# Inverting the 16x16 diagonal blocks of a gated delta rule by joining blocks of 4 to 8 and 8 to 16 on VectorE

## The chip, the cores and the metric

The kernel runs on one core of a Trainium2 chip. The metric is the device time of one execution in microseconds (us); the engines are TensorE (PE), VectorE (DVE), ScalarE (ACT), GpSimd (POOL) and the queue of SyncE (SP), which issues the DMAs.

## The reference

A layer of two parts: a gated delta rule attention (16 key heads, 32 value heads, 2 sequences of 512 tokens, width 256) and a mixture of 8 experts with a shared expert. Only the attention matters here. After a projection, a causal convolution over 4 taps and SiLU, the delta rule goes in chunks, and in each chunk a unit lower triangular matrix is inverted:

```python
decay = jnp.tril(jnp.exp(jnp.tril(dg)))
M = -jnp.tril(jnp.einsum('bhnik,bhnjk->bhnij', k_beta, k) * decay, k=-1)
T = solve_triangular(eye - M, jnp.broadcast_to(eye, M.shape), lower=True)
v_new = T @ v_beta
...
vn = v_i - kcd_i @ state
out = inter + attn @ vn
state = state * jnp.exp(g_last) + (k_i * jnp.exp(g_last - g_i)).T @ vn
```

The reference takes chunks of 64 tokens; the kernel takes chunks of 128, which gives the same result, so that it inverts 128x128 matrices.

## The kernel before

The work is a loop over the 16 key heads. A head has 8 units (2 sequences x 4 chunks of 128 tokens) and 2 value heads, hence M = 16 matrices of 128x128 to invert. Each engine has its own hand-ordered program, `body(n)`, in which the serial part of head n (the inverse's larger merges, the recurrence over 4 chunks in `recur`, the output) is interleaved with the preparation of heads n+1 and n+2 (projections, convolution, Gram matrices, the start of the next inverse). Semaphores tie the engines together; nothing is scheduled by a tool. One body lasts some 80 us, and there are 16 of them; the first 15 prepare a next head.

The inverse of a head goes like this. `n_of` on VectorE makes the 16 matrices in `nmat`. `blocks_out` on SP copies their 8 x 16 diagonal blocks of 16x16 through memory into `nblk`, in which each of the 128 partitions holds one whole block as 16 rows of 16 values. `invert_blocks` on VectorE (lines 1229 to 1255) inverts all 128 blocks at once, in `ublk`. `blocks_back` on SP brings the inverses back, and TensorE joins them to 32, 64 and 128 (`merge16`, `merge32`, `merge64`).

`invert_blocks` goes column by column. For column i it multiplies the i x i part that is done by the new column of `nblk` (L1242, into the scratch `prod`) and sums the products (L1245, into column i of `ublk`); each waits for the one before:

```python
pv = prod[:, 0:i * i].rearrange("p (c j) -> p c j", c=i)
ds.did(d.tensor_tensor(pv, ublk[:, 0:i, 0:i], nblk[:, 0:i, i].unsqueeze(1).to_broadcast([P, i, i]), ALU.mult))
ds.wait()
t = d.tensor_reduce(ublk[:, 0:i, i], pv, AX.X, ALU.add)
```

Column 1 is a copy (L1238); at the end `ublk` is copied transposed into `tblk` (L1255), and SP waits for that copy. The first operand is read along its rows, the second down a column of `nblk`, with a step of 16 values (64 bytes).

For the first head the whole of it runs at once, ahead of the loop. For head n+1 it is cut in five parts that stand in `body(n)` on VectorE in the gaps of the recurrence, where VectorE would wait for TensorE: columns 1 to 5 in `recur(n, 1)`, 6 to 8 in `recur(n, 2)`, 9 to 10 and 11 to 12 in `recur(n, 3)`, and 13 to 15 with the copy behind `recur(n, 3)`. In each chunk the order on VectorE is w_ (L1279), vd (L1292, not in chunk 3), gz (L1194), the part of the inverse, Xm (L1304, the chunk's output), st (L1317, the new state, not in chunk 3).

What stands around it on the other engines:

- GpSimd gates the outputs of two chunks at a time (`gate`, L522, two instructions), then masks the next decays (`mask_rows`, L465, one large instruction), takes the reciprocal root of the sums of squares (L510, L513), and scales the outputs by it (L528, two instructions). `gate(n, 1)` waits for the Xm of chunk 3.
- ScalarE squares the gated outputs (L1003); VectorE sums the squares in `out_sums` (L1329, tile ss_out), and GpSimd's L510 waits for those sums.
- TensorE transposes the scaled outputs (L763) and multiplies by Wo (L777), in two halves; between the halves stands one projection (L671). Then it transposes v of the next head (L693), ScalarE copies it (L935), and GpSimd scales it (L496).
- Behind the last `out_sums` VectorE goes on with the convolutions of head n+2 (L1178), the sums of the output (`accumulate`, L1339) and SiLU (L1188).

Of the kernel before, what the change touches and what calls it, by code (L numbers as in the profile page):

```python
# [34 lines left out]
ALU = mybir.AluOpType  # L35
ACT = mybir.ActivationFunctionType
AX = mybir.AxisListType

P = 128
# [9 lines left out]
BLK = 16  # L49
# [16 lines left out]

PRO_NORM, PRO_ABS, PRO_G, PRO_DVE = 2, 10, 14, 20
PRO_POOL, PRO_ACT = 3 + 3 + E + 8 + 4 + 1, 6
CONV_STEPS, BASE_STEPS = 2 * 8, 2 * BLK - 4

GROUPS = (0, 2, 1, 3)
MASKED = -1e30
# [49 lines left out]
def build(nc, x_in, w_qkvz, w_ba, conv_w, a_log, dt_bias, norm_w, w_out, router_w, w_gate, w_up, w_down,  # L122
# [4 lines left out]
    with ExitStack() as ctx:  # L127
        def sb(name, shape):
            return ctx.enter_context(nc.sbuf_tensor(name, shape, F32))
# [55 lines left out]
        nblk = sb("nblk", [P, BLK, BLK])  # L185
        ublk = sb("ublk", [P, BLK, BLK])
        tblk = sb("tblk", [P, BLK, BLK])
        prod = sb("prod", [P, BLK * BLK])
        Xm = sb("Xm", [P, M, P])
        U1 = sb("U1", [P, M, P])  # L190
        T1 = sb("T1", [P, M, P])
# [23 lines left out]
        def lin_x():  # L215
# [3 lines left out]
        logits, probs, first, second = (rest[:, i * UNITS * E:(i + 1) * UNITS * E]  # L219
                                        .rearrange("p (u e) -> p u e", u=UNITS) for i in range(4))  # L220
# [883 lines left out]
        def _(d):  # L1104
# [66 lines left out]
            def conv(h, j):  # L1171

                d.wait_ge(s["tap_done"], h * 8 + j + 1)
                ds = Steps(d, s["conv_step"], h * CONV_STEPS + 2 * j)
                for back in range(1, TAPS):
                    if back > 1:
                        ds.wait()
                    t = d.scalar_tensor_tensor(y_of(h, j)[:, back:], ring_a[j % 4][:, 0:S - back],  # L1178
                                               tap_of(TAPS - 1 - back, h, j), y_of(h, j)[:, back:], ALU.mult, ALU.add)
                    if back < TAPS - 1:  # L1180
                        ds.did(t)
                    else:
                        t.then_inc(drained_a[j % 4], 1)

            def silu(h, j):

                d.wait_ge(s["tanh_done"], h * 8 + j + 1)
                d.scalar_tensor_tensor(y_of(h, j), th[:, j % 2], 1.0, y_of(h, j), ALU.add, ALU.mult  # L1188
                                       ).then_inc(s["act_done"], 1)
# [26 lines left out]
            def a_of(h, parity):  # L1216
                for g in range(4):
                    times_decays(g, attn[parity], 0).then_inc(drained_a[g], 1)
# [7 lines left out]
                                        dec[:, ms], ALU.mult)  # L1226
                return t

            def invert_blocks(h, lo=1, hi=BLK):

                ds = Steps(d, s["base_step"], h * BASE_STEPS + (2 * lo - 3 if lo > 1 else 0))
                if lo == 1:
                    d.wait_ge(s["raw_loaded"], (h + 1) * 16)
                else:
                    ds.wait()
                for i in range(lo, hi):
                    if i == 1:
                        ds.did(d.tensor_copy(ublk[:, 0:1, 1], nblk[:, 0:1, 1]))  # L1238
                        ds.wait()
                        continue  # L1240
                    pv = prod[:, 0:i * i].rearrange("p (c j) -> p c j", c=i)
                    ds.did(d.tensor_tensor(pv, ublk[:, 0:i, 0:i],  # L1242
                                           nblk[:, 0:i, i].unsqueeze(1).to_broadcast([P, i, i]), ALU.mult))
                    ds.wait()
                    t = d.tensor_reduce(ublk[:, 0:i, i], pv, AX.X, ALU.add)  # L1245
                    if i < BLK - 1:
                        ds.did(t)
                        if i < hi - 1:
                            ds.wait()
                    else:  # L1250
                        t.then_inc(s["base_done"], 1)
                if hi == BLK:
                    assert 2 * lo - 3 + ds.k == BASE_STEPS or lo == 1, ds.k
                    d.wait_ge(s["base_done"], h * 2 + 1)
                    d.tensor_copy(tblk[:].rearrange("p i c -> p c i"), ublk[:]).then_inc(s["base_done"], 1)  # L1255

            def merge32_t(n):

                d.wait_ge(s["u16_done"], n + 1)
                d.transpose(T64[0:96, :, 0:32], U32[0:96]).then_inc(s["t32_done"], 1)  # L1260
                d.transpose(T64[32:64, :, 32:64], U32[32:64])

            def merge32_top(n):

                d.wait_ge(s["u32_filled"], n + 1)
# [75 lines left out]
            def body(n, parity, more, most):  # L1341
                if more:
                    conv(n + 1, 4)
                    conv(n + 1, 5)
                merge32_t(n)
                if more:
                    conv(n + 1, 6)
                    conv(n + 1, 7)
                    silu(n + 1, 4)
                    silu(n + 1, 5)  # L1350
                merge32_top(n)
                if more:
                    square_sums(n + 1)
                    n_of(n + 1)
                    a_of(n + 1, 1 - parity)
                    silu(n + 1, 6)
                    silu(n + 1, 7)
                invert = [lambda lo=lo, hi=hi: invert_blocks(n + 1, lo, hi)
                          for lo, hi in ((1, 6), (6, 9), (9, 11), (11, 13), (13, BLK))] if more else [lambda: None] * 5
                recur(n, 0, ())  # L1360
                z_gate(n, 0)
                recur(n, 1, (lambda: z_gate(n, 1), invert[0]))
                z_gate(n, 2)
                recur(n, 2, (lambda: z_gate(n, 3), invert[1]))
                out_sums(n, 0)
                out_sums(n, 1)
                recur(n, 3, invert[2:4])
                invert[4]()
                out_sums(n, 2)
                out_sums(n, 3)  # L1370
                if most:
                    conv(n + 2, 0)
                    conv(n + 2, 1)
                accumulate(n, 0)
                if most:
                    conv(n + 2, 2)
                    conv(n + 2, 3)
                    silu(n + 2, 0)
                    silu(n + 2, 1)
                accumulate(n, 1)  # L1380
                if most:
                    silu(n + 2, 2)
                    silu(n + 2, 3)
# [10 lines left out]
            conv(1, 1)  # L1394
            silu(1, 0)
            silu(1, 1)
            invert_blocks(0)
            conv(1, 2)
            conv(1, 3)
            silu(1, 2)  # L1400
# [10 lines left out]
            t = d.tensor_copy(comb[:, :, E:FT], ones[:, 0:UNITS * 2].rearrange("p (u e) -> p u e", e=2))  # L1411
# [130 lines left out]
```

## Time and profile before

| | us |
|---|---|
| median of 3 runs (lowest to highest) | 1530.76 (1530.27 to 1533.31) |
| the profiled execution's own time | 1530.3 |
| its span, first to last instruction | 1528.6 |
| PE busy | 1264.4 (83%) |
| DVE busy | 1176.3 (77%) |
| ACT busy | 619.7 (41%) |
| POOL busy | 451.6 (30%) |
| products of the inverse, DVE L1242, 224 instructions | 133.2 |
| sums of the inverse, DVE L1245, 224 instructions | 55.3 |

The shares of busy time say that two engines are nearly full, and not which of them ends each stretch. That is read from the chain of waits, which follows the work back from the last instruction, and from the order of instructions in time within one body. A duration in the trace begins when the engine takes up an instruction, so that it holds also the time in which the instruction stands still inside the engine.

### The profile page before, as it was taken

Reading aid. Unit: us, or ns where it says so; the run is one execution under the profiler, and the core shown is the slowest. Engines: PE = TensorE matmul, PEld = TensorE weight load, DVE = VectorE, ACT = ScalarE, POOL = GpSimd, SP = SyncE. Lnnn points to the kernel's source line nnn. Section 1 sums busy time; section 2 is a strip of 40 time slices with the busy share of each in tenths; the row PEclk is TensorE's granted clock in tenths of the full one; section 3 lists DMA queues with packets and bytes.
Section 4 is the critical chain, followed back from the end, with each engine's and each line's share of the span. In section 5 each row is a group of like instructions: output and inputs, shape, how many; then the busy total and the mean of one; then the engine's idle time right before and its main releaser. Section 6 shows DMA issues by size and latency. Waiting matters only on the chain.

```text
span 1528.6 us, 30056 instructions
## 1 busy us (share of the span) xinstructions
PE 1264.4 (83%) x11768; PEld 943.3 (62%) x11768; DVE 1176.3 (77%) x2456; ACT 619.7 (41%) x1406; POOL 451.6 (30%) x344
## 2 busy tenths in 40 slices
PE   3648888897979798989888888888888988774995
PEld 2326666675757575757576766666666666663563
DVE  4676888788897979796979797978887888155556
ACT  1415544445354545453535353545444443230110
POOL 2122424233324233332424151424242422130000
PEclk8767989798989889897989897989898989695998
DMA  1121111111111111111121211111111110120110
GB/s 35 51 50 40 47 33 48 32 49 35 42 42 42 41 42 41 43 41 42 34 50 34 49 34 46 25 34 44 31 49 32 49 28 15 27 69 1 31 31 28
DMA packets 189676, 58.68 MB, mean 38 GB/s; under 512 B 124673, under 2 KB 189441, under 8 KB 189537
## 3 DMA queue, kind: packets, MB, share of 16 engines
q1 hardware_dynamic: 189536, 56.77, 15.7%
q8 instruction: 95, 1.56, 0.4%
q14 instruction: 45, 0.36, 0.1%
HBM read 45.06 MB, written 7.47 MB: 34 GB/s over the span
## 4 chain that ended last, share of the span: by engine, by line
PE 48%; DVE 40%; ACT 4%; POOL 3%; issue 3%; DMA 1%; POOLq 0%; DVEq 0%; ACTq 0%
DVE yv L1178 9%; DVE prod L1242 8%; PE bank L682 7%; PE bank L702 6%; PE bank L777 5%; PE bank L850 5%; DVE yqk L1188 4%; PE bank L657 4%; PE bank L716 4%; PE bank L733 4%; DVE yqk L1178 3%; DVE ublk L1245 3%; DVE ss_out L1329 2%; PE bank L744 2%; PE bank L654 2%
## 5 line engine op out<-in xcount | busy, mean ns | idle before, releaser
L522 POOL TENSOR_TENSOR Xm<-Xm,gz 128x512 f32<-128x512 f32 x64 | 85.9, 1352 | 313.9 <-DVE Xm L1304 309.0
L1178 DVE SCALAR_TENSOR_TENSOR yqk<-bank,convT,yqk 128x511 f32<-128x511 f32 (+2 forms) x192 | 140.7, 746 | 14.9 <-ACT yqk L898 10.4
L1178 DVE SCALAR_TENSOR_TENSOR yv<-bank,convT,yv 128x511 f32<-128x511 f32 (+2 forms) x192 | 140.7, 746 | 11.2 <-ACT yv L898 6.5
L777 PE MATMUL bank<-Wo,T 128*128 128x256 f32 x512 | 140.3, 435 | 7.6 <-ACT T L1012 6.1
L1242 DVE TENSOR_TENSOR prod<-ublk,nblk 128x4 f32<-128x4 f32 (+6 forms) x224 | 133.2, 595 | 6.2
L671 PE MATMUL bank<-xnT,Wqk 128*128 128x512 f32 x256 | 124.5, 614 | 13.1 <-DMA Wqk<-L_attn_W_qkvz_dram 7.6
L777 PEld LDWEIGHTS bank<-Wo,T 128*128 128x128 f32 x512 | 110.3, 221 | 31.9 <-issue 9.9
L671 PE MATMUL bank<-xnT,Wv 128*128 128x512 f32 x256 | 123.5, 616 | 0.3 <-DVE yqk L1178 0.2
L682 PE MATMUL bank<-Wz,xnT 128*128 128x256 f32 x512 | 122.0, 381 | 0.0
L1225 DVE TENSOR_TENSOR nmat<-bank,dec 128x256 f32<-128x256 f32 x128 | 48.1, 418 | 72.0 <-POOL dec L479 53.1
L682 PEld LDWEIGHTS bank<-Wz,xnT 128*128 128x128 f32 x512 | 95.6, 192 | 11.8
L496 POOL TENSOR_TENSOR v<-v,k_norm 128x2048 f32<-128x2048 f32 x16 | 57.6, 3602 | 149.8 <-ACT v L935 149.8
L716 PE MATMUL bank<-st,yqk 128*128 128x256 f32 x384 | 92.3, 383 | 6.6 <-DVE st L1317 6.6
L1188 DVE SCALAR_TENSOR_TENSOR yqk<-th,yqk 128x512 f32<-128x512 f32 x64 | 85.9, 1377 | 11.4 <-ACT th L905 11.2
L702 PE MATMUL bank<-yqk 128*128 128x256 f32 x256 | 92.1, 537 | 2.6 <-ACT ktok L924 2.6
L716 PEld LDWEIGHTS bank<-st,yqk 128*128 128x128 f32 x384 | 70.3, 190 | 29.3 <-DVE Xm L1304 17.8
L763 PE MATMUL bank<-ident,Xm 128*128 128x128 f32 x256 | 42.4, 304 | 55.0 <-POOL Xm L528 54.8
L476 POOL TENSOR_TENSOR src_scale<-scal,k_inv 128x16 f32<-128x16 f32 x16 | 3.5, 217 | 283.2 <-DVE k_inv L1208 283.2
L1279 DVE SCALAR_TENSOR_TENSOR w_<-bank,scal,v 128x128 f32<-128x128 f32 x192 | 53.9, 343 | 42.0 <-PE bank L716 42.0
L913 ACT ACTIVATE th<-bank 128x512 f32<-128x512 f32 x64 | 38.1, 596 | 111.3 <-PE bank L682 111.3
L702 PEld LDWEIGHTS bank<-yqk 128*128 128x128 f32 x256 | 70.6, 283 | 19.9 <-ACT ktok L924 3.0
L984 ACT ACTIVATE qs<-bank,scal 128x128 f32<-128x128 f32 x192 | 54.7, 368 | 66.4 <-PE bank L716 66.4
(177 smaller groups left out, 2671.2 us busy)
## 6 DMA issues: line engine op xcount, KB each, us to landing
dec<-decay_rows SPq DMA_DIRECT2D x32, 512.0 KB, 5.4
Wqk<-L_attn_W_qkvz_dram SPq DMA_DIRECT2D x16, 256.0 KB, 2.9
Wv<-L_attn_W_qkvz_dram SPq DMA_DIRECT2D x16, 256.0 KB, 6.1
Wz<-L_attn_W_qkvz_dram SPq DMA_DIRECT2D x16, 256.0 KB, 2.9
Wo<-L_attn_W_out_dram SPq DMA_DIRECT2D x16, 256.0 KB, 3.2
U<-U SPq DMA_DIRECT2D x64, 64.0 KB, 2.3
attn<-_attn_hidden_states_dram SPq DMA_DIRECT2D x2, 1024.0 KB, 5.6
raw_blocks<-nmat SPq DMA_DIRECT2D x128, 16.0 KB, 1.7
```

The source lines that it names most:

```text
L522: po.tensor_tensor(core[:, ms], core[:, ms], gz[:, ms], ALU.mult).then_inc(s["x_gated"], 1)
L657: mm = pe.matmul(ring_b[g][64:P, cs], nmat[0:64, m, 64:P], T64[0:64, m], start=True, stop=True)
L671: mm = pe.matmul(ring_a[j % 4][:], w[:, k], xnT[:, k, b * S:(b + 1) * S], start=(k == 0), stop=(k == KT - 1))
L682: mm = pe.matmul(ring_a[g][:, i * 256:(i + 1) * 256], xnT[:, k, u * P:(u + 1) * P], Wz[:, k], start=(k == 0), stop=(k == KT - 1))
L702: mm = pe.matmul(ring_a[g][:, i * 256:(i + 1) * 256], by_channel(h, 1, u), by_channel(h, slice(0, 2), u), start=True, stop=True)
L716: mm = pe.matmul(ring_b[j % 4][:, b * 256:(b + 1) * 256], by_channel(n, 1 - x_, u), st[:, b], start=True, stop=True)
L733: mm = pe.matmul(ring_b[j % 4][:, r * D:(r + 1) * D], U2[:, u * R + r], rhs, start=True, stop=True)
L777: mm = pe.matmul(ring_b[OUTJ[k] % 4][:, i * 256:(i + 1) * 256], xT[:, 4 * g + 2 * i + r], Wo[:, r], start=(r == 0), stop=(r == R - 1))
L850: mm = pe.matmul(bank[2 * b + x_][:], w[:, k], xnT[:, k, b * S:(b + 1) * S], start=(k == 0), stop=(k == KT - 1))
L1178: t = d.scalar_tensor_tensor(y_of(h, j)[:, back:], ring_a[j % 4][:, 0:S - back], tap_of(TAPS - 1 - back, h, j), y_of(h, j)[:, back:], ALU. ...
L1188: d.scalar_tensor_tensor(y_of(h, j), th[:, j % 2], 1.0, y_of(h, j), ALU.add, ALU.mult).then_inc(s["act_done"], 1)
L1242: ds.did(d.tensor_tensor(pv, ublk[:, 0:i, 0:i], nblk[:, 0:i, i].unsqueeze(1).to_broadcast([P, i, i]), ALU.mult))
```

## The change

The blocks of 16 are inverted by joining. `invert_small` inverts the four 4x4 blocks on the diagonal of each 16x16 block column by column as before, all four in one instruction (a copy, and two pairs of product and sum). `invert_merge` then joins two inverted blocks of a size to one of twice the size: x = n01 u11, then u01 = u00 x, each as one product over all (r, c, k) and one sum over k. For blocks of 4 there are two pairs of blocks, with an instruction each; for blocks of 8 there is one pair and products of 512 values. The copy into `tblk` is left as it was, and is a part of its own (`finish`). The five parts stand in the body at the same five places. What is computed is the same.

```diff
-CONV_STEPS, BASE_STEPS = 2 * 8, 2 * BLK - 4
+CONV_STEPS, BASE_STEPS = 2 * 8, 12
...
-        prod = sb("prod", [P, BLK * BLK])
+        prod = sb("prod", [P, 512])
+        xblk = sb("xblk", [P, 64])
...
+            def diagonal_blocks(t, size, count, row=0, col=0):
+                return bass.AP(t[:].tensor, t[:].offset + row * BLK + col,
+                               ap=[list(t[:].ap[0]), [(BLK + 1) * (BLK // count), count], [BLK, size], [1, size]])
+            def invert_small(h, ds):
+                d.wait_ge(s["raw_loaded"], (h + 1) * 16)
+                n_, u_ = (diagonal_blocks(t, 4, 4) for t in (nblk, ublk))
+                ds.did(d.tensor_copy(u_[:, :, 0, 1:2], n_[:, :, 0, 1:2]))
+                for i in (2, 3):
+                    pv = prod[:, 0:4 * i * i].rearrange("p (b c j) -> p b c j", b=4, c=i)
+                    ds.wait()
+                    ds.did(d.tensor_tensor(pv, u_[:, :, 0:i, 0:i],
+                                           n_[:, :, 0:i, i].unsqueeze(2).to_broadcast([P, 4, i, i]), ALU.mult))
+                    ds.wait()
+                    ds.did(d.tensor_reduce(u_[:, :, 0:i, i], pv, AX.X, ALU.add))
+            def invert_merge(ds, size, second, last=None):
+                pairs = BLK // (2 * size)
...
+                x = xblk[:, 0:pairs * size * size].rearrange("p (b r c) -> p b r c", b=pairs, r=size)
+                pv = prod[:, 0:pairs * size ** 3].rearrange("p (b r c k) -> p b r c k", b=pairs, r=size, c=size)
+                left, right, dst = (u00, x, u01) if second else (n01, u11, x)
+                shape = [P, size, size, size]
+                ds.wait()
+                for b in range(pairs):
+                    t = d.tensor_tensor(pv[:, b], left[:, b].unsqueeze(2).to_broadcast(shape),
+                                        right[:, b].rearrange("p k c -> p c k").unsqueeze(1).to_broadcast(shape),
+                                        ALU.mult)
+                ds.did(t)
+                ds.wait()
+                for b in range(pairs):
+                    t = d.tensor_reduce(dst[:, b], pv[:, b], AX.X, ALU.add)
...
+                def middle():
+                    invert_merge(ds, 4, False)
+                    invert_merge(ds, 4, True)
+                return [lambda: invert_small(h, ds), middle, lambda: invert_merge(ds, 8, False),
+                        lambda: invert_merge(ds, 8, True, True), finish]
```

A head's inverse has 30 instructions before and 18 now, with about as many products (1239 before, 1332 now).

The order of VectorE's instructions in the first body, in chunk 2, from gz of the third group (L1194 before, L1195 now) to the chunk's output Xm. Before:

```order
L1194 SCALAR_TENSOR_TENSOR gz<-th,bank 128x512
L1242 TENSOR_TENSOR prod<-ublk,nblk 128x36
L1245 TENSOR_REDUCE ublk<-prod 128x6
L1242 TENSOR_TENSOR prod<-ublk,nblk 128x49
L1245 TENSOR_REDUCE ublk<-prod 128x7
L1242 TENSOR_TENSOR prod<-ublk,nblk 128x64
L1245 TENSOR_REDUCE ublk<-prod 128x8
L1304 TENSOR_TENSOR Xm<-qs,bank 128x256 x2
```

And in the changed kernel:

```order
L1195 SCALAR_TENSOR_TENSOR gz<-th,bank 128x512
L1261 TENSOR_TENSOR prod<-nblk,ublk 128x64 x2
L1267 TENSOR_REDUCE xblk<-prod 128x16 x2
L1261 TENSOR_TENSOR prod<-ublk,xblk 128x64 x2
L1267 TENSOR_REDUCE ublk<-prod 128x4x4 x2
L1335 TENSOR_TENSOR Xm<-qs,bank 128x256 x2
```

Three columns gave way to the join of 4 to 8, eight instructions for six, two by two without a wait between them.

The same engine in chunk 3, from w_ to Xm. Before:

```order
L1279 SCALAR_TENSOR_TENSOR w_<-bank,scal,v 128x128 x4
L1242 TENSOR_TENSOR prod<-ublk,nblk 128x81
L1245 TENSOR_REDUCE ublk<-prod 128x9
L1242 TENSOR_TENSOR prod<-ublk,nblk 128x100
L1245 TENSOR_REDUCE ublk<-prod 128x10
L1242 TENSOR_TENSOR prod<-ublk,nblk 128x121
L1245 TENSOR_REDUCE ublk<-prod 128x11
L1242 TENSOR_TENSOR prod<-ublk,nblk 128x144
L1245 TENSOR_REDUCE ublk<-prod 128x12
L1304 TENSOR_TENSOR Xm<-qs,bank 128x256 x2
```

And in the changed kernel:

```order
L1310 SCALAR_TENSOR_TENSOR w_<-bank,scal,v 128x128 x4
L1261 TENSOR_TENSOR prod<-nblk,ublk 128x512
L1267 TENSOR_REDUCE xblk<-prod 128x64
L1261 TENSOR_TENSOR prod<-ublk,xblk 128x512
L1267 TENSOR_REDUCE ublk<-prod 128x8x8
L1335 TENSOR_TENSOR Xm<-qs,bank 128x256 x2
```

Eight instructions became four, with 512 products each in place of 81 to 144.

Behind chunk 3, up to the first convolution of head n+2. Before:

```order
L1304 TENSOR_TENSOR Xm<-qs,bank 128x256 x2
L1242 TENSOR_TENSOR prod<-ublk,nblk 128x169
L1245 TENSOR_REDUCE ublk<-prod 128x13
L1242 TENSOR_TENSOR prod<-ublk,nblk 128x196
L1245 TENSOR_REDUCE ublk<-prod 128x14
L1242 TENSOR_TENSOR prod<-ublk,nblk 128x225
L1245 TENSOR_REDUCE ublk<-prod 128x15
L1255 COPY tblk<-ublk 128x16x16
L1329 TENSOR_REDUCE ss_out<-sq 128x4 x2
L1178 SCALAR_TENSOR_TENSOR yqk<-bank,convT,yqk 128x511
```

And in the changed kernel:

```order
L1335 TENSOR_TENSOR Xm<-qs,bank 128x256 x2
L1280 COPY tblk<-ublk 128x16x16
L1360 TENSOR_REDUCE ss_out<-sq 128x4 x2
L1179 SCALAR_TENSOR_TENSOR yqk<-bank,convT,yqk 128x511
```

Six instructions are gone from between Xm and the copy. On the other engines the order is unchanged.

## Rows read from the trace of the kernel before

**Rows 1.** The page: chain that ended last, by engine and by line.

```profile
PE 48%; DVE 40%; ACT 4%; POOL 3%; issue 3%; DMA 1%; POOLq 0%; DVEq 0%; ACTq 0%
DVE yv L1178 9%; DVE prod L1242 8%; PE bank L682 7%; PE bank L702 6%; PE bank L777 5%; PE bank L850 5%; DVE yqk L1188 4%; PE bank L657 4%; PE bank L716 4%; PE bank L733 4%; DVE yqk L1178 3%; DVE ublk L1245 3%; DVE ss_out L1329 2%; PE bank L744 2%; PE bank L654 2%
```

**Rows 2.** Chain of waits in one body, 636 to 717 us: start, length, what.

```profile
639.36 1.73 PE bank L682 x8
...
645.00 1.88 DVE prod L1242
```

**Rows 3.** Timeline of DVE in that body: start, length, instruction.

```profile
644.92 1.95 DVE L1242 TENSOR_TENSOR prod<-ublk,nblk 128x36 f32<-128x36 f32 x1
...
648.09 0.74 DVE L1304 TENSOR_TENSOR Xm<-qs,bank 128x256 f32<-128x256 f32 x2
...
652.00 0.29 DVE L1242 TENSOR_TENSOR prod<-ublk,nblk 128x81 f32<-128x81 f32 x1
...
653.25 1.15 DVE L1242 TENSOR_TENSOR prod<-ublk,nblk 128x121 f32<-128x121 f32 x1
...
655.83 0.74 DVE L1304 TENSOR_TENSOR Xm<-qs,bank 128x256 f32<-128x256 f32 x2
...
660.43 0.39 DVE L1255 COPY tblk<-ublk 128x256 f32<-128x256 f32 x1
660.65 1.26 DVE L1329 TENSOR_REDUCE ss_out<-sq 128x4 f32<-128x512 f32 x2
```

**Rows 4.** Timeline of POOL in that body, with what ended its idle time.

```profile
639.46 1.27 POOL L522 TENSOR_TENSOR Xm<-Xm,gz 128x512 f32<-128x512 f32 x1 [16.91 <-DVE Xm L1304]
...
642.25 4.53 POOL L465 TENSOR_TENSOR dec<-dec,below 128x2048 f32<-128x2048 f32 x1
...
653.13 2.17 POOL L528 TENSOR_TENSOR Xm<-Xm,rr_out 128x512 f32<-128x512 f32 x2
656.70 2.86 POOL L522 TENSOR_TENSOR Xm<-Xm,gz 128x512 f32<-128x512 f32 x2 [1.40 <-DVE Xm L1304]
...
663.98 2.04 POOL L528 TENSOR_TENSOR Xm<-Xm,rr_out 128x512 f32<-128x512 f32 x2
```

**Rows 5.** Timeline of ACT in that body: the squares of the last gated group.

```profile
659.59 0.63 ACT L1003 ACTIVATE sq<-Xm 128x512 f32<-128x512 f32 x1 [0.86 <-POOL Xm L522]
```

**Rows 6.** Timeline of PE in that body: both halves of the output.

```profile
656.83 3.69 PE L777 MATMUL bank<-Wo,T 128*128 128x256 f32 x16 [0.43 <-ACT T L1012]
660.36 1.88 PE L671 MATMUL bank<-xnT,Wqk 128*128 128x512 f32 x4
665.17 0.63 PE L763 MATMUL bank<-ident,Xm 128*128 128x128 f32 x4 [2.93 <-POOL Xm L528]
...
667.05 4.91 PE L777 MATMUL bank<-Wo,T 128*128 128x256 f32 x16
```

**Rows 7.** Timeline of DVE ahead of the loop: the first head's inverse.

```profile
95.55 0.14 DVE L1238 COPY ublk<-nblk 128x1 f32<-128x1 f32 x1
...
96.12 4.43 DVE L1242 TENSOR_TENSOR prod<-ublk,nblk 128x9 f32<-128x9 f32 x1
...
102.65 0.27 DVE L1242 TENSOR_TENSOR prod<-ublk,nblk 128x64 f32<-128x64 f32 x1
102.94 0.22 DVE L1245 TENSOR_REDUCE ublk<-prod 128x8 f32<-128x64 f32 x1
...
107.71 0.54 DVE L1242 TENSOR_TENSOR prod<-ublk,nblk 128x225 f32<-128x225 f32 x1
...
108.94 4.51 DVE L1178 SCALAR_TENSOR_TENSOR yqk<-bank,convT,yqk 128x511 f32<-128x511 f32 x6
```

**Rows 8.** Groups of DVE by line: busy us, mean ns of one, idle before.

```profile
L1329 DVE TENSOR_REDUCE ss_out<-sq 128x4 f32<-128x512 f32 x64 | 40.5, 673 | 3.0 <-ACT sq L1003 3.0
L1472 DVE TENSOR_TENSOR yqk<-yqk,best 128x64 f32<-128x64 f32 x1 | 0.2, 225 | 0.0
```

**Rows 9.** Busy time by stretch: PE, PEld, DVE, ACT, POOL, then PEclk, DMA share, GB/s.

```profile
666.00:668.00 2.00, 1.83 (x6) 1.55 (x7) 2.00 (x4) 1.23 (x3) 0.02 (x1) 0.53 0.36 34
```

More of the change, by code:

```diff
@@ L1227, in times_decays @@
                 return t
[L1229 to L1233, printed above, removed]
-                else:
[L1235 to L1253, printed above, removed]
@@ new lines, in invert_merge @@
+            def invert_merge(ds, size, second, last=None):
+                pairs = BLK // (2 * size)
+                u00 = diagonal_blocks(ublk, size, pairs)
+                u11 = diagonal_blocks(ublk, size, pairs, size, size)
+                u01 = diagonal_blocks(ublk, size, pairs, 0, size)
+                n01 = diagonal_blocks(nblk, size, pairs, 0, size)
+                x = xblk[:, 0:pairs * size * size].rearrange("p (b r c) -> p b r c", b=pairs, r=size)
[11 more added lines that the diff above has]
+                    t = d.tensor_reduce(dst[:, b], pv[:, b], AX.X, ALU.add)
+                if last is None:
+                    ds.did(t)
+                else:
+                    t.then_inc(s["base_done"], 1)
@@ L1254, in invert_blocks, with finish @@
+            def invert_blocks(h):
+                ds = Steps(d, s["base_step"], h * BASE_STEPS)
+                def finish():
+                    assert ds.k == BASE_STEPS, ds.k
                     d.wait_ge(s["base_done"], h * 2 + 1)
                     d.tensor_copy(tblk[:].rearrange("p i c -> p c i"), ublk[:]).then_inc(s["base_done"], 1)
+                def middle():
[3 more added lines that the diff above has]
+                        lambda: invert_merge(ds, 8, True, True), finish]
@@ L1357, in body @@
                     silu(n + 1, 7)
-                invert = [lambda lo=lo, hi=hi: invert_blocks(n + 1, lo, hi)
-                          for lo, hi in ((1, 6), (6, 9), (9, 11), (11, 13), (13, BLK))] if more else [lambda: None] * 5
+                invert = invert_blocks(n + 1) if more else [lambda: None] * 5
                 recur(n, 0, ())
@@ L1396, in _ @@
             silu(1, 1)
-            invert_blocks(0)
+            for part in invert_blocks(0):
+                part()
             conv(1, 2)
```

## The prediction

> **What bounds the kernel now.** I read the chain of waits first, since busy shares of 83% and 77% don't say which engine ends a stretch. The chain lies 48% on PE and 40% on DVE, and the inverse alone holds 8% (products) and 3% (sums) of it [rows 1]. Work of DVE that could hide in PE's gaps is thus not all hidden. Where, is read from the chain inside one body: in chunk 1 it runs through PE (the z projection, L682), so the first part of the inverse there is covered; from the first product in chunk 2 on it runs through the inverse [rows 2].
>
> Next I laid the timelines of DVE and POOL beside each other. Some products take far longer than others of about their size: 36 values 1.95 us, 121 values 1.15 us [rows 3], 9 values 4.43 us [rows 7], while 64 values take 0.27 and 225 values 0.54 [rows 7]. The long ones end just behind an instruction of POOL: the product of 36 ends at 646.87, the mask on POOL at 646.78 [rows 3, 4]. So a DVE product with both operands in SBUF stands still while POOL runs a large operation on SBUF. Sums and copies don't show it. Both engines pay: POOL's two gates behind chunk 3 take 2.86 with products beside them [rows 4].
>
> Behind the last product stands a chain over four engines: sums of squares on DVE to 661.91, root and scaling on POOL, transposes on PE, which has idled 2.93 by then, and the second half of the output [rows 3, 4, 6]. What ends the sums earlier starts all of that earlier.
>
> **Prices.** Undisturbed products cost 0.27 at 64 values and 0.54 at 225 [rows 7], so 0.27/161 = 1.7 ns a value, and 0.54 + 287 x 1.7 ns = 1.03 at 512. These read one operand with a step of 64 bytes. Without such a step 64 values take 0.225 [rows 8]; with 1 ns a value, from sums of 64 and 512 at 0.22 and 0.673 [rows 7, 8], 512 would take 0.69. The first product of the join of 8 steps by 64 bytes again (`ublk`): 1.03. The second reads `xblk` with a step of 32 bytes, which no row shows: between 0.69 and 1.03. I take 1.03, since the stepped products are the same kind of instruction; at 0.69 the whole saving would be 0.34 larger 16 times, 5.4. A sum of 512 costs 0.68. A gap between dependent instructions is 0.03 (102.65 + 0.27 to 102.94 [rows 7]); of two without a wait between them I let the second start 0.08 before the first ends, an estimate from the two Xm that take 0.74 together [rows 3].
>
> The Trainium skill (SBUF — State Buffer, Door 1: The DMA port swizzle) says that SBUF is read in lines of 16 bytes and that each access that crosses to a new line pays. By that rule 32 bytes pay as 64 do; the row at 64 bytes agrees that a step costs. By the rule the sum below stands as it is; if 32 bytes were free, it would grow by those 5.4.
>
> **Chunk 1 (small blocks).** Five instructions for nine, in front of an Xm that waits for PE anyway: nothing. If that cover went, it would still be a gain, since the part is shorter.
>
> **Chunk 2 (join of 4 to 8).** The first product stands still until the mask ends, as now, and ends some 0.1 behind it. Left are a second product (0.19), two sums (0.36), two products (0.46), two sums (0.36) and three gaps: 1.46 after 646.87 against the 1.22 until Xm at 648.09 [rows 3]. Xm starts 0.08 before the last sum ends (above), and chunk 1's shorter part lets the gates and the mask end a little (0.1) sooner: 0.1 **lost**.
>
> **Chunk 3 (join of 8 to 16).** The first product starts at 652.00 [rows 3] and ends at 653.03, ahead of POOL's scaling at 653.13 [rows 4]; its sum ends at 653.75. The second product meets the first of the two scalings, which ends at 654.17 (half of 2.04 [rows 4]), and needs 0.90 from there (1.03 without the start that the wait hides): 655.07. Its sum ends at 655.78, and Xm starts at 655.70 instead of 655.83 [rows 3]: 0.13 **gained**. POOL's second scaling is pushed back to end at 656.1, before the gates need POOL.
>
> **Behind chunk 3.** Now: Xm ends at 656.57, the sums at 661.91 [rows 3], 5.34. Five of six products and sums are no longer there to hold POOL or DVE. Then: 0.13 to the first gate [rows 3, 4], two gates at 1.27 less overlap, 2.52 [rows 4]; the square 0.66 with its wake-up [rows 5]; one sum 0.67 + 0.06 [rows 8]. That is 4.04, a **gain of 1.30**. The copy into `tblk` (0.39) hides under the gates; if it too stood still behind a gate, it would still end before the squares are there. SP gets its inverse 4 us earlier, which nobody waits for.
>
> A body gains 1.30 + 0.13 - 0.1 = 1.33, and 15 bodies hold an inverse: 20.0.
>
> **The first head.** Now 95.55 to 108.94, 13.39, of which a product stands 4.43 under POOL's mask [rows 7]; the new second product of the small blocks meets the same mask, until 100.6. From there: a sum 0.23, the join of 4 1.76 (as above, with the first product), the join of 8 twice 1.77, the copy 0.23 until the convolution starts: 106.36. ACT, PE and DVE all continue from that convolution, so all of **2.6** counts.
>
> **PE's clock.** While PE waits 2.93 for the scaled outputs, its granted clock falls: 0.53 at 666 to 668 us [rows 9], between the levels 2.4 and 1.2 GHz, and the second half of the output takes 4.91 where the first takes 3.69 [rows 6]. The wait shrinks to about 1.5. Whether the clock still falls then, no row shows: 0 to 1.22 saved in each of 14 bodies (in the 15th PE waits longer), 0 to 17. The saving counts, because the transposes of v, their copies, POOL's scaling and SiLU come right behind. The new wait is half of the old one, so I expect that the clock stays up in about two of three bodies: 11.3.
>
> **Sum.** 20.0 + 2.6 + 11.3 = 33.9 from the profiled execution's 1530.3, which is 0.5 under the median: **1496.4**. Without the clock's part 1507.7; with all of it and a cheap second product 1530.3 - 22.6 - 17 - 5.4 = 1485.3.
>
> **The rivals.**
>
> *The clock falls as before.* PE still waits, and the chip may treat 1.5 as it treats 2.93. Everything else stands: 1507.7. For it: every second half is preceded by that wait. Against it: half the wait is gone. 0.30.
>
> *Products that cost more.* The new patterns have three free dimensions with two broadcasts; no row has that. At 2.3 ns a value the two large products add 0.61 and the small ones 0.13 to a body, so it gains 0.6; with the first head 11 in all, no clock saved: 1519. 0.08.
>
> *Covered after all.* If PE's projections or ACT's exponentials behind chunk 3 end last in place of the sums, only the first head's 2.6 remains: 1527.7, within what can be told from no change. Against it: PE stands idle 2.93 there [rows 6]. 0.06.
>
> *Slower: the two engines block each other with longer turns.* The 512-value products hold POOL's scalings back as POOL holds them. Up to 1.9 ns a value the first product ends before the scaling starts. Beyond, it delays it, the second product waits for that, and Xm and both gates follow: each ns a value costs a body 1.02 in the large products and 0.22 in the small. At 2.8 ns the body's 1.33 is used up; that is where it turns. At 3.4, each operand charged as the stepped one is, a body loses 0.7 and the first head gains 0.5: 1530.3 + 10.5 - 0.5 = 1540. For it: the 4.43 and 1.95 [rows 3, 7]. Against it: 1.7 ns held from 64 to 225 values. 0.06.
>
> The Trainium skill (SBUF — State Buffer, Who interferes with whom) has the rule behind this: a VectorE instruction with two SBUF inputs and a GpSimd one that reads SBUF exclude each other for the whole instruction, and whichever is issued first wins. The trace agrees (1.95 and 4.43 for tiny products). By that rule a longer product is a longer hold.
>
> **How the numbers follow.** Forecast 0.50, the clock as before 0.30, dearer products 0.08, covered 0.06, slower 0.06. A measurement here tells about 0.2% (3 us) from no change. Faster: 0.88; same 0.06; slower 0.06. The range takes in the forecast, the clock rival and the price of the second product: from 1485 to 1512, the upper end some 4 above 1507.7 for prices a little off; it leaves out the last three.
>
> **What would show it.** Right: products of 512 near 1.03 undisturbed and sums near 0.68; the first of chunk 2 still standing under the mask; gates behind chunk 3 at 2.5 for two; sums ending some 4.0 behind Xm; PE's wait ahead of the second half near 1.5; DVE's products and sums of the inverse well under the 188 us of before. The second half's length, 3.7 or 4.9, decides between the forecast and the first rival. Wrong: 512 products above 2.3 ns a value, scalings on POOL (L528) much over 2.04 for two without room behind them, or PE's wait as long as before.

## The result, and the profile after

The changed kernel takes 1481.03 us (median of 4 runs, 1480.56 to 1484.04); the kernel before, in runs on the same chip, 1530.51 (median of 4 runs, 1527.76 to 1533.31). The ratio is 0.968, with a 95% interval from 0.966 to 0.970. It is faster, as forecast, but by 49.5 us where 33.9 were predicted, and 1481.0 lies 4 below the low end of the range. The profiled execution has a span of 1479.4 (before 1528.6) and a mean granted clock of TensorE of 0.907 (before 0.879).

The chain that ended last, from the page of the changed kernel, by engine and by line; it answers to [rows 1]:

```profile
PE 45%; DVE 42%; POOL 4%; ACT 4%; issue 4%; DMA 1%; POOLq 0%; DVEq 0%; ACTq 0%
DVE yv L1179 10%; DVE yqk L1179 8%; PE bank L683 8%; PE bank L703 5%; DVE prod L1261 5%; DVE yqk L1189 5%; PE bank L851 5%; PE bank L658 4%; PE bank L717 4%; PE bank L734 4%; PE bank L778 3%; POOL Xm L523 3%; PE bank L745 2%; PE bank L655 2%; PE bank L754 2%
```

The products are down from 8% to 5%, their sums are gone from the list, and VectorE's convolutions (L1179) hold 18% where they held 12%: they end more stretches now.

The timeline of VectorE in one body (start, length, instruction; what ended an idle time stands in brackets), from the first product of chunk 2 on:

```profile
623.06 1.93 DVE L1261 TENSOR_TENSOR prod<-nblk,ublk 128x64 f32<-128x64 f32 x2
...
625.40 0.45 DVE L1261 TENSOR_TENSOR prod<-ublk,xblk 128x64 f32<-128x64 f32 x2
...
630.06 1.03 DVE L1261 TENSOR_TENSOR prod<-nblk,ublk 128x512 f32<-128x512 f32 x1
...
631.85 1.33 DVE L1261 TENSOR_TENSOR prod<-ublk,xblk 128x512 f32<-128x512 f32 x1
...
633.82 0.74 DVE L1335 TENSOR_TENSOR Xm<-qs,bank 128x256 f32<-128x256 f32 x2
634.48 0.38 DVE L1280 COPY tblk<-ublk 128x256 f32<-128x256 f32 x1
...
637.89 0.69 DVE L1360 TENSOR_REDUCE ss_out<-sq 128x4 f32<-128x512 f32 x1 [0.54 <-ACT sq L1004]
638.49 4.54 DVE L1179 SCALAR_TENSOR_TENSOR yqk<-bank,convT,yqk 128x511 f32<-128x511 f32 x6
642.94 1.28 DVE L1370 TENSOR_TENSOR acc<-acc,bank 128x512 f32<-128x512 f32 x2
```

And POOL's timeline in the same body:

```profile
631.20 2.89 POOL L529 TENSOR_TENSOR Xm<-Xm,rr_out 128x512 f32<-128x512 f32 x2
634.69 2.50 POOL L523 TENSOR_TENSOR Xm<-Xm,gz 128x512 f32<-128x512 f32 x2 [0.60 <-DVE Xm L1335]
...
640.65 2.04 POOL L529 TENSOR_TENSOR Xm<-Xm,rr_out 128x512 f32<-128x512 f32 x2
```

Against [rows 3, 4]: the first product of chunk 2 still stands (1.93 for a pair, where the second pair takes 0.45), the second product of 512 stands a little behind POOL's first scaling (1.33), and POOL's two scalings take 2.89 together. Behind Xm no product is left; two gates take 2.50 instead of 2.86, and the last sum ends at 638.58, 4.02 behind the end of Xm (before 5.34).

PE's timeline, in this body and then in the next one: the transposes ahead of the second half of the output, and that half. It answers to [rows 6].

```profile
641.84 0.63 PE L764 MATMUL bank<-ident,Xm 128*128 128x128 f32 x4 [1.54 <-POOL Xm L529]
...
643.68 5.41 PE L778 MATMUL bank<-Wo,T 128*128 128x256 f32 x16 [0.21 <-DVE acc L1370]
...
719.94 0.63 PE L764 MATMUL bank<-ident,Xm 128*128 128x128 f32 x4 [1.54 <-POOL Xm L529]
...
721.78 3.72 PE L778 MATMUL bank<-Wo,T 128*128 128x256 f32 x16 [0.21 <-DVE acc L1370]
```

The wait is 1.54 in both, down from 2.93. Yet the second half takes 5.41 in one body and 3.72 in the next. Over the 14 bodies it is 3.72 in 8 and 5.41 in 6; before, it lay between 4.65 and 5.41 in all 14.

There is a second stretch at the lower clock, later in the body: the last transposes of q and k, the merges of 32 (L634 before, L635 after) and 64 and the start of the Gram products. Busy time by stretch before (the columns of [rows 9]; PEclk is the third number from the end):

```profile
691.00:697.00 6.00, 4.45 (x89) 4.34 (x89) 4.01 (x9) 2.45 (x5) 0.70 (x2) 0.50 0.01 3
697.00:703.00 6.00, 6.00 (x23) 4.89 (x22) 1.73 (x5) 2.53 (x7) 5.09 (x4) 0.50 0.00 0
```

And after, the same work in the body with the slow second half (two rows) and in the next one (two rows):

```profile
668.00:674.00 6.00, 4.46 (x83) 4.36 (x78) 4.37 (x9) 2.92 (x6) 1.17 (x2) 0.50 0.01 3
674.00:680.00 6.00, 6.00 (x23) 4.68 (x22) 2.27 (x6) 2.06 (x6) 4.63 (x4) 0.66 0.00 0
...
744.00:750.00 6.00, 4.45 (x96) 4.25 (x95) 4.87 (x10) 3.00 (x6) 1.25 (x2) 0.70 0.01 3
750.00:756.00 6.00, 6.00 (x30) 4.80 (x30) 2.72 (x8) 1.98 (x6) 4.55 (x4) 0.73 0.00 0
```

0.50 is the lower of the two levels, 1.2 GHz. Before, this stretch lay at it from about 687 to 704; after, about 10 us of it in the first body and about 7 in the second.

Where the time went is best seen from the mean over the 14 full bodies, each counted from the first instruction of its inverse (worked out from the timelines):

| us after the body's first inverse instruction | before | after | gain | new in this stage |
|---|---|---|---|---|
| last sum behind chunk 3 ends | 25.06 | 23.59 | 1.47 | 1.47 |
| the scaling of v ends (POOL L496, now L497) | 41.65 | 39.57 | 2.08 | 0.61 |
| first merge of 64 ends on PE (L657, now L658) | 61.12 | 58.50 | 2.62 | 0.54 |
| next body begins | 79.79 | 76.86 | 2.93 | 0.31 |

Half of a body's gain comes from the sums; the rest arises later, in stages that the change doesn't touch. Of the span's gain of 49.2, the 14 bodies hold 14 x 2.93 = 41.0. Another 2.6 lie in the first head's inverse, 0.9 between it and the first body's, 3.5 behind the last inverse (of them 1.2 at the sums of the 15th body), and 1.2 ahead of any inverse. That last part is taken for chance: the first inverse starts between 93.9 and 98.2 us in the kernels of this study, which have the same work ahead of it.

### The profile page after: what moved, and what is told of

Read it like the earlier page. It is cut to its first block, busy times and chain, and to the rows that moved or that the text cites. A ratio compares the mean times of both kernels' runs of the same rounds, so it can differ in the third digit from the quotient of the medians.

```text
span 1479.4 us, 29864 instructions
## 1 busy us (share of the span) xinstructions
PE 1236.8 (84%) x11768; PEld 918.3 (62%) x11768; DVE 1114.5 (75%) x2264; ACT 622.7 (42%) x1406; POOL 457.6 (31%) x344
## 4 chain that ended last, share of the span: by engine, by line
PE 45%; DVE 42%; POOL 4%; ACT 4%; issue 4%; DMA 1%; POOLq 0%; DVEq 0%; ACTq 0%
DVE yv L1179 10%; DVE yqk L1179 8%; PE bank L683 8%; PE bank L703 5%; DVE prod L1261 5%; DVE yqk L1189 5%; PE bank L851 5%; PE bank L658 4%; PE bank L717 4%; PE bank L734 4%; PE bank L778 3%; POOL Xm L523 3%; PE bank L745 2%; PE bank L655 2%; PE bank L754 2%
## 5 line engine op out<-in xcount | busy, mean ns | idle before, releaser
L523 POOL TENSOR_TENSOR Xm<-Xm,gz 128x512 f32<-128x512 f32 x64 | 80.7, 1272 | 293.6 <-DVE Xm L1335 287.2
L1179 DVE SCALAR_TENSOR_TENSOR yqk<-bank,convT,yqk 128x511 f32<-128x511 f32 (+2 forms) x192 | 140.8, 746 | 14.2 <-ACT yqk L899 9.7
L1179 DVE SCALAR_TENSOR_TENSOR yv<-bank,convT,yv 128x511 f32<-128x511 f32 (+2 forms) x192 | 140.8, 746 | 11.2 <-ACT yv L899 6.5
L778 PE MATMUL bank<-Wo,T 128*128 128x256 f32 x512 | 130.5, 413 | 3.3 <-DVE acc L1370 2.9
L778 PEld LDWEIGHTS bank<-Wo,T 128*128 128x128 f32 x512 | 103.3, 207 | 24.9 <-DVE acc L1370 6.3
L497 POOL TENSOR_TENSOR v<-v,k_norm 128x2048 f32<-128x2048 f32 x16 | 57.7, 3604 | 136.8 <-ACT v L936 136.8
L703 PE MATMUL bank<-yqk 128*128 128x256 f32 x256 | 87.1, 513 | 2.6 <-ACT ktok L925 2.6
L1189 DVE SCALAR_TENSOR_TENSOR yqk<-th,yqk 128x512 f32<-128x512 f32 x64 | 82.5, 1324 | 6.8 <-ACT th L906 6.6
L745 PEld LDWEIGHTS bank<-vn,attn 128*128 128x128 f32 x512 | 66.3, 193 | 22.1 <-issue 21.1
L672 PEld LDWEIGHTS bank<-xnT,Wqk 128*128 128x128 f32 x256 | 47.9, 197 | 51.4 <-issue 50.0
L529 POOL TENSOR_TENSOR Xm<-Xm,rr_out 128x512 f32<-128x512 f32 x64 | 78.1, 1242 | 2.5
```

The lines of the kernel that those rows point to most:

```text
L523: po.tensor_tensor(core[:, ms], core[:, ms], gz[:, ms], ALU.mult).then_inc(s["x_gated"], 1)
L529: po.tensor_tensor(core[:, ms], core[:, ms], rr_out[:, ms].unsqueeze(2).to_broadcast([P, 4, D]), ALU.mult).then_inc(s["x_scaled"], 1)
L672: mm = pe.matmul(ring_a[j % 4][:], w[:, k], xnT[:, k, b * S:(b + 1) * S], start=(k == 0), stop=(k == KT - 1))
L703: mm = pe.matmul(ring_a[g][:, i * 256:(i + 1) * 256], by_channel(h, 1, u), by_channel(h, slice(0, 2), u), start=True, stop=True)
L745: mm = pe.matmul(ring_b[j % 4][:, r * D:(r + 1) * D], attn[parity][:, u * R + r], vn[:, b, r], start=True, stop=True)
L778: mm = pe.matmul(ring_b[OUTJ[k] % 4][:, i * 256:(i + 1) * 256], xT[:, 4 * g + 2 * i + r], Wo[:, r], start=(r == 0), stop=(r == R - 1))
```

## The experiments

The theory, A in the expectations: what counts is that sums behind chunk 3 end earlier, because no product of two SBUF operands stands against POOL's gates there, and that PE's shorter wait lets its clock stay up. Its first rival, B: there is just less VectorE work behind Xm, whatever its kind. In the runs on the clock the rival is called D: what PE does in its wait changes nothing behind it. None of the kernels leaves out computation.

**Run 1, the work put back as sums.** Four sums of 512 values, which have one operand, ahead of the copy into `tblk`, for every head but the first:

```diff
...
+for k in range(4):
+    js.did(d.tensor_reduce(junk[:, 64*k:64*k+64], prod[:].rearrange("p (a b) -> p a b", b=8), AX.X, ALU.add))
+js.wait()
```

> The changed kernel (1481 us) with 2.5 us of extra sums on VectorE behind the output of chunk 3 (four sums of 512 values, ahead of the copy into tblk), about the undisturbed length of the six instructions that the change took from there. Theory A, the products there cost by standing in the way of GpSimd's gates and being held by them: sums don't touch what GpSimd uses, the two gates stay at 2.5 us, the sums of squares end 4.0 to 4.2 us behind the chunk's output, and the time stays at 1481 to 1486. Rival B, it is VectorE's work as such that the change took off the path: 1.3 us or more a body comes back, 1500 or more.

Measured: 1486.1 (1483.3 to 1488.3), ratio 0.973 [0.971, 0.975]. VectorE and POOL:

```profile
636.96 2.46 DVE L1284 TENSOR_REDUCE junk<-prod 128x64 f32<-128x512 f32 x4
```

```profile
637.17 2.50 POOL L524 TENSOR_TENSOR Xm<-Xm,gz 128x512 f32<-128x512 f32 x2 [0.60 <-DVE Xm L1342]
```

The gates take 2.50 beside 2.46 of sums, and the last sum of squares still ends 23.58 behind the body's start. Work of that length delays nothing there, and the time is far from the 1500 of B: B falls. Still, the median is 5.1 above the changed kernel's, the two intervals of the ratio don't touch, and it lies at the upper end of what was expected. The profiled execution, the shortest of its runs, shows 2.1 of that, on PE: its output products take 1.1 more and the merges to 32 1.5 more in all. Where the rest went is not shown.

**Run 2, the work put back as products.** The three last column pairs of the kernel before, into a scratch tile at the same place:

```diff
...
+for i in (13, 14, 15):
+    pv = prod[:, 0:i * i].rearrange("p (c j) -> p c j", c=i)
+    js.did(d.tensor_tensor(pv, ublk[:, 0:i, 0:i], nblk[:, 0:i, i].unsqueeze(1).to_broadcast([P, i, i]), ALU.mult))
+    js.wait()
+    js.did(d.tensor_reduce(junk[:, 0:i], pv, AX.X, ALU.add))
+    js.wait()
```

> The changed kernel with the last three pairs of product and sum of the kernel before put back behind the output of chunk 3, into a scratch that nobody reads. Theory A: the gates take 2.86 us again, the sums of squares end 5.3 us behind the chunk's output, TensorE waits some 2.9 us ahead of the output's second half, its clock falls there in every body, and the time is back at 1515 to 1527; what is left of the gain is the first head (2.6) and chunk 3. Rival B: 2.7 us of VectorE's work more, as much as in the run with sums, and the same time as that run.

Measured: 1524.1 (1521.7 to 1525.8), ratio 0.997 [0.996, 0.998]. POOL's gates, then PE:

```profile
655.22 2.86 POOL L524 TENSOR_TENSOR Xm<-Xm,gz 128x512 f32<-128x512 f32 x2 [0.60 <-DVE Xm L1345]
```

```profile
663.71 0.63 PE L765 MATMUL bank<-ident,Xm 128*128 128x128 f32 x4 [2.87 <-POOL Xm L530]
...
665.54 5.13 PE L779 MATMUL bank<-Wo,T 128*128 128x256 f32 x16
```

The gates are back at 2.86, PE's wait at 2.87, and the second half is slow in all 14 bodies. Some 44 of the 49.5 us hang on these six instructions, the clock's part included; the joining elsewhere is worth the rest.

**Run 3, the clock alone.** The kernel *before*, with five products of 256 columns on PE in the wait of 2.93, their result overwritten by the transposes:

```diff
 free_b(pe, n, XTJ[k])
+if k == 2:
+    for _ in range(5):
+        pe.matmul(ring_b[XTJ[k] % 4][:, 0:256], ident[:], xnT[:, 0, 0:256], start=True, stop=True)
```

> The kernel before with five extra products of 128x256 on TensorE in its 2.93 us of waiting ahead of the output's second half, into a bank that the transposes overwrite; VectorE's work is untouched. Theory A, the clock's part of the gain is real and comes from the length of that wait: the second half takes 3.7 us in place of 4.7 to 5.4 in every body, GpSimd's scaling of v ends 1.2 us or more sooner, and the merges to 32 run at the higher clock more often: 1503 to 1513. Rival D, the wait has nothing to do with the clock's fall, or the time found there is lost again: 1526 or more.

Measured: 1500.0 (1496.4 to 1503.1), ratio 0.980 [0.977, 0.984]: 30 us with no work removed, more than expected. PE's timeline and two groups:

```profile
653.86 2.32 PE L763 MATMUL bank<-xnT,ident 128*128 128x256 f32 x10
656.86 0.66 PE L766 MATMUL bank<-ident,Xm 128*128 128x128 f32 x4 [0.69 <-POOL Xm L528]
...
658.79 3.72 PE L780 MATMUL bank<-Wo,T 128*128 128x256 f32 x16 [0.21 <-DVE acc L1342]
```

```profile
L780 PE MATMUL bank<-Wo,T 128*128 128x256 f32 x512 | 119.3, 386 | 9.2 <-ACT T L1015 6.1 <-DVE acc L1342 2.9 <-issue 0.3
...
L634 PE MATMUL bank<-U,X 32*32 32x32 f32 x1024 | 22.2, 203 | 0.7 <-ACT X L959 0.7
```

The second half takes 3.72 in all 14 bodies, and the sums end at 25.07 as before. The merges to 32, which nobody touched, fall from 29.5 to 22.2 in all, while the Gram products rise from 92.1 to 94.9. D falls.

**Run 4, the clock held in the changed kernel too** (the same edit with three products, run beside run 3):

> The changed kernel with three such products in the 1.54 us that TensorE still waits there. In the changed kernel 8 of 14 bodies keep the clock (second half 3.72 us, body 75.5 us) and 6 don't (5.41 and 78.1). Theory A: all 14 keep it, 6 x 2.6 us less: 1465. Rival D: 1478 or more.

Measured: 1477.2 (1473.2 to 1479.3), ratio 0.966 [0.962, 0.970]. PE's output products:

```profile
L781 PE MATMUL bank<-Wo,T 128*128 128x256 f32 x512 | 120.1, 388 | 3.4 <-DVE acc L1373 3.0
```

The second half is 3.72 in all 14, but bodies still take 75.3 to 77.0: the later stretch at the lower clock moves onto the Gram products (up to 6.5 us for one head). That is a gain far smaller than expected: the intervals of the ratio overlap with the changed kernel's, and the run does not decide against its D (1478 or more). Its use is the difference to run 3: with the second half at the higher clock in both, the change is worth 1500.0 - 1477.2 = **22.8**, though the runs of each spread over 6 to 7 us.

**Run 5, the inverse handed over later.** The copy into `tblk` behind the second convolution of head n+2:

```diff
 recur(n, 3, invert[2:4])
-invert[4]()
...
     conv(n + 2, 1)
+invert[4]()
 accumulate(n, 0)
```

> The changed kernel with the copy into tblk moved behind the first two convolutions of the head after next, so that the inverse leaves VectorE some 9 us later than in the changed kernel and 4 us later than in the kernel before. Theory A: nobody waits for the inverse, the time stays within 4 us of 1481 (the copy of 0.4 us now stands among work that was hidden before). Rival C, the earlier inverse is what let the merges start sooner: a body loses 1 us or more, 1497 or more.

Measured: 1497.3 (1493.1 to 1498.7), ratio 0.979 [0.978, 0.981]: 16 slower than the changed kernel, so this expectation failed, and the time is the one of its rival C, that the later inverse costs by itself. The copy stands ahead of the accumulate, on which the second half waits, and moves it by 0.2 (28.69 to 28.88). Only 6 of 14 second halves are fast (3.72) then. Four of PE's groups:

```profile
L778 PE MATMUL bank<-Wo,T 128*128 128x256 f32 x512 | 135.1, 423 | 6.3 <-DVE acc L1370 5.9
...
L703 PE MATMUL bank<-yqk 128*128 128x256 f32 x256 | 90.2, 528 | 2.6 <-ACT ktok L925 2.6
...
L635 PE MATMUL bank<-U,X 32*32 32x32 f32 x1024 | 27.0, 222 | 0.7 <-ACT X L957 0.7
...
L618 PE MATMUL bank<-T,nmat 32*32 32x16 f32 x2048 | 20.5, 180 | 3.4 <-issue 3.4
```

PE's output products take 4.6 more than in the changed kernel (130.5), the merges to 32 and the Gram products 5.3 more. The 0.2 itself makes 2.8 in 14 bodies, and 3.4 are gaps in the merge of 16 that no wait explains ("issue", the longest 2.5). These parts overlap and don't add up to the loss: the 14 bodies are 12.9 longer in all, and 3.6 of the profiled execution's 16.7 lie ahead of any inverse (97.9 for 94.4), in the part taken for chance above.

**Run 6, is it the clock or the late hand-over?** Run 5 with run 4's products. By C the 16 us stay.

> The run with the late copy into tblk (1497) and the run that keeps TensorE at work in its wait (1477), both edits in one. In the run with the late copy no engine waited for the inverse, and 5 bodies of 14 kept the clock in place of 8. Theory A, the 16 us lost there were the clock's: with the wait filled they are gone, 1474 to 1482. Rival C, the later inverse costs by itself: some 16 us over the run with the filled wait, 1490 or more.

Measured: 1479.1 (1476.4 to 1486.9), ratio 0.967 [0.964, 0.970]. PE's output products:

```profile
L781 PE MATMUL bank<-Wo,T 128*128 128x256 f32 x512 | 119.2, 386 | 6.3 <-DVE acc L1373 5.9
```

With PE kept busy the hand-over costs nothing that can be told from run 4; C falls. What run 5 lost was thus mostly the clock. (The expectation's 5 fast bodies in run 5 are 6.) This run's profiled execution, the longest of its runs, has more of the gaps without a wait: 7.2 and 10.5 in the two products of the merge of 16 (L618, L616), where the changed kernel has none and 4.9.

**Run 7, the second join of 8 to 16 moved behind the sums of squares:**

```diff
-recur(n, 3, invert[2:4])
-invert[4]()
+recur(n, 3, invert[2:3])
 out_sums(n, 2)
 out_sums(n, 3)
+invert[3]()
+invert[4]()
```

> The changed kernel with the second join of 8 to 16 moved from chunk 3 to behind the sums of squares. Theory A: the output of chunk 3 then waits for TensorE alone and comes some 0.9 us sooner, GpSimd's scalings take 2.04 us again, TensorE's wait ahead of the second half falls below 1 us and its clock stays up in every body; the 2.1 us that VectorE now has ahead of the convolutions are covered by its wait for GpSimd's scaling of v. 1462 to 1476. Rival: the convolutions end the path there, a body loses 1 us, 1495.

Measured: 1532.5 (1528.5 to 1533.2), ratio 1.0026 [1.0016, 1.0037]. It was to be faster than the changed kernel; it is 0.3% slower than the kernel before. VectorE, POOL and PE:

```profile
662.14 1.09 DVE L1261 TENSOR_TENSOR prod<-ublk,xblk 128x512 f32<-128x512 f32 x1
...
668.64 1.27 DVE L1370 TENSOR_TENSOR acc<-acc,bank 128x512 f32<-128x512 f32 x2
```

```profile
662.30 0.99 POOL L511 TENSOR_TENSOR rr_out<-ss_out,q_eps 128x8 f32<-128x8 f32 x1 [1.46 <-DVE ss_out L1360]
```

```profile
666.27 0.63 PE L764 MATMUL bank<-ident,Xm 128*128 128x128 f32 x4 [1.81 <-POOL Xm L529]
...
669.38 6.56 PE L778 MATMUL bank<-Wo,T 128*128 128x256 f32 x16 [1.48 <-DVE acc L1370]
```

The sums end 0.53 sooner (23.06 behind the body's start), but then three things follow. POOL's addition of 8 values takes 0.99 for 0.20, where the product on VectorE started before it (662.14 and 662.30). The convolutions and the accumulate start behind product, sum and copy, and PE waits 1.48 for the accumulate: its second half starts 1.5 later (30.2). And behind waits of 1.81, 0.37 and 1.48 around two short transposes, the second half takes 6.56, at a granted clock of 0.56 (669.4 to 675.9); in every other body it takes some 5.4.

**Run 8, the merges too.** Run 4 with two more products in PE's wait of 1.37 ahead of the first merge to 32 (L637 in the changed kernel):

> The changed kernel with TensorE kept at work in its wait ahead of the output's second half (as in the run that took 1477), and also by two products of 128x256 in its 1.37 us of waiting for VectorE's transposes ahead of the first merge to 32. Theory A, the rest of the gain lies in the clock during the merges and the Gram matrices: the merge to 32 takes 1.2 us in all 14 bodies and the body some 75.3 us in more of them: 1462 to 1473. Rival D, what TensorE does in that wait changes nothing behind it: 1475 to 1480.

Measured: 1474.9 (1471.2 to 1476.3), ratio 0.965 [0.962, 0.967]. Within the spread of run 4, so it decides nothing. The first merge to 32 takes 1.20 in all 14 bodies, but the second (L635 in the changed kernel) does so only in 9, where run 4 has 10.

**Run 9, the accumulate first.** Run 4 with the accumulate ahead of the first convolution of head n+2:

```diff
+accumulate(n, 0)
 if most:
     conv(n + 2, 0)
     conv(n + 2, 1)
-accumulate(n, 0)
-if most:
     conv(n + 2, 2)
```

> The changed kernel with the wait filled as in the run that took 1477, and with the first two sums of the output (L1370) moved ahead of the first convolutions on VectorE. In the changed kernel TensorE's second half begins when the second of these sums frees a bank, 0.2 us behind what else it needs. Theory A: the second half starts 0.2 to 0.5 us sooner, 1468 to 1476. Rival, that start is set by GpSimd's scaling alone and the convolutions now come 1.2 us later: 1477 or more.

Measured: 1472.8 (1470.9 to 1475.4), ratio 0.964 [0.961, 0.967]. The second half no longer waits:

```profile
640.01 0.63 PE L767 MATMUL bank<-ident,Xm 128*128 128x128 f32 x4 [0.43 <-POOL Xm L529]
640.57 3.69 PE L781 MATMUL bank<-Wo,T 128*128 128x256 f32 x16
...
645.90 0.66 PE L694 MATMUL bank<-ident,yv 128*128 128x128 f32 x4 [0.34 <-DVE yqk L1182]
```

It starts 0.3 sooner (28.37), yet the scaling of v ends at 38.86, as in the fast bodies of the changed kernel: the last transposes of v now wait for VectorE's convolutions, which end that stage. Its median is the lowest here, some 8 us under the changed kernel's. All its runs lie below all of the changed kernel's, as those of runs 4 and 8 do, and the two intervals of the ratio just touch; from run 8 it can't be told apart.

## Why the prediction was right and wrong

- **Prices, right.** The products of 512 take 1.03 undisturbed (predicted 1.03), and the second one, whose step of 32 bytes no row had shown, costs the same; the sums 0.69 (0.68). From the first head's inverse on VectorE:

```profile
94.36 0.16 DVE L1239 COPY ublk<-nblk 128x4 f32<-128x4 f32 x1
...
95.44 4.58 DVE L1261 TENSOR_TENSOR prod<-nblk,ublk 128x64 f32<-128x64 f32 x2
...
101.28 1.01 DVE L1261 TENSOR_TENSOR prod<-nblk,ublk 128x512 f32<-128x512 f32 x1
...
103.05 1.07 DVE L1261 TENSOR_TENSOR prod<-ublk,xblk 128x512 f32<-128x512 f32 x1
...
105.11 2.29 DVE L1179 SCALAR_TENSOR_TENSOR yqk<-bank,convT,yqk 128x511 f32<-128x511 f32 x3
```

  The rival of dearer products falls. By the rule of lines of 16 bytes in the Trainium skill (SBUF — State Buffer, Door 1: The DMA port swizzle), a step of 32 bytes pays as one of 64 does. The trace agrees: 1.07 for the step of 32 bytes, 1.01 for that of 64; no run here has a product of 512 without a step. (The 0.69 named for that case is a little high: 0.225 and 448 values at 1 ns are 0.67.)
- **First head, right, in part by luck.** 94.36 to 105.11 is 10.75 for 13.39: 2.64 (predicted 2.6). The product that met the mask was the join's first pair, not the small blocks' second as I had it. So less was left to do behind the mask than I had counted; but the mask ended 5.36 behind the inverse's first instruction and not 4.97 as before, and the two nearly cancel.
- **Behind chunk 3, right.** 5.34 to 4.02, a gain of 1.32 (1.30); runs 1 and 2 show the reason: sums beside the gates cost nothing, products cost nearly all.
- **Chunks 2 and 3, a little low.** I took -0.1 and +0.13; up to the sums a body gains 1.47, so these two hold 0.15 together. The term of 20.0 is 14 x 1.47 and 1.21 in the 15th body: 21.8.
- **Slower by blocking, no.** The second product stands 0.3 behind a scaling, as worked out, and delays nobody. But run 7 shows that the mechanism exists: 0.53 gained at the sums, 0.79 lost at POOL's small addition, and PE's second half starts 1.5 later, behind the accumulate.
- **Covered after all, no.** The wait fell to 1.54 (near 1.5 forecast), and the second half starts 1.5 earlier. It waits 0.21 for VectorE's accumulate now, which the prediction did not name.
- **The term that failed: PE's clock.** I priced it at 0 to 1.22 in each of 14 bodies and took two of three, 11.3, for the second half of the output alone. That part came out near, at 9.1 in the 14 bodies (a mean of 5.09 down to 4.44, fast in 8 of 14). But the share of two of three was a guess from the halved wait, and its nearness is luck: bodies with the same wait go either way. The bound of 1.22 was too low as well, since it was read from one body; run 3, fast in all 14, gains 1.37 a body there, 19 in all. What the term left out is the second stretch at the lower clock, which the trace of before holds too: the merges and the Gram products, 0.50 through 691 to 703. The prediction took them as work of fixed length. PE's groups, before:

```profile
L777 PE MATMUL bank<-Wo,T 128*128 128x256 f32 x512 | 140.3, 435 | 7.6 <-ACT T L1012 6.1 <-DVE acc L1339 1.3 <-issue 0.3
L702 PE MATMUL bank<-yqk 128*128 128x256 f32 x256 | 92.1, 537 | 2.6 <-ACT ktok L924 2.6
...
L634 PE MATMUL bank<-U,X 32*32 32x32 f32 x1024 | 29.5, 232 | 0.7 <-ACT X L956 0.7
```

  and after:

```profile
L778 PE MATMUL bank<-Wo,T 128*128 128x256 f32 x512 | 130.5, 413 | 3.3 <-DVE acc L1370 2.9
L703 PE MATMUL bank<-yqk 128*128 128x256 f32 x256 | 87.1, 513 | 2.6 <-ACT ktok L925 2.6
...
L635 PE MATMUL bank<-U,X 32*32 32x32 f32 x1024 | 24.8, 214 | 0.7 <-ACT X L957 0.7
```

  The merges to 32 gain 4.7 and the Gram products 5.0, as much again as the output products (9.8). In the table of the bodies, what arises behind the sums is 0.61 + 0.54 + 0.31 = 1.46 a body, 20.4 in 14 where I had 11.3. That all of it is the clock is argued from these three groups, whose 19.5 come near it; that the clock alone can do as much is shown by run 3 (30 us on the kernel before, with the sums where they were). Runs 3 and 4 agree with the size of the rest: 22.8 with the second half at the higher clock in both, against 20.0 + 2.6 = 22.6, as near as that only by luck, given the spread of the runs.

  So of the 49.2 between the profiled executions, 21.8 lie at the sums, 2.6 in the first head and 20.4 behind the sums. The other 4.4 (0.9 behind the first head, 2.3 behind the sums of the 15th body, 1.2 ahead of all) no term named. The upper bound of 17 for the clock was thus no bound, and the range's low end of 1485, which rested on it, was too high. That end even held 5.4 for a cheap second product, which did not come.

The Trainium skill (TensorE: Matmul & The Clock Gate, HAM oscillation — how this bites in real kernels) describes a loop whose waits for DMA drop PE to the lower clock in every turn, and advises ordering the loop so that PE stays at the higher one. The runs agree that a wait in a loop can do this: filling one gave 30 us in run 3. Here the wait is for GpSimd, of 2.93 and even of 1.54, and it was filled, not moved.

Open is why a body's second half is fast or slow after the same wait of 1.54 (from the third body on the two alternate), and what the gaps of PE without a wait in runs 5 and 6 are.

## What to carry to other kernels

Where an edit shortens a wait of PE, look for every stretch of the loop at the lower granted clock, not just the one behind that wait, and price them all: a later stretch shifts and shrinks with the first. Before removing work for the clock's sake, try filling the wait: a few unused products on PE gave 30 us here with nothing else changed. Products of two SBUF operands on VectorE belong where GpSimd is idle; sums can stand beside it (run 1).

## What the runs showed of the hardware

- A wait of 1.54 on PE is followed by 3.72 or by 5.41 for the same 16 products; with the second half's start 0.2 later (run 5) it is fast in 6 bodies for 8, and the kernel is 16 us slower.
- The lock between VectorE and POOL goes both ways: products of 64 values took 4.58 behind POOL's mask, and a POOL addition of 8 values took 0.99 behind a VectorE product of 1.09. POOL's power of 8 values did not hold VectorE: a product of 512 took 1.03 beside it (630.06, with the power from 629.47 to 631.12). That the first to start holds the other off is as the Trainium skill has it (SBUF — State Buffer, Who interferes with whom). That rule knows no exception for the power, so there the measurement decides.
